# A gated cross-attention and mixture-of-experts kernel: how the last group's one-hot rows of the expert list are made, and in what order the list's small steps stand

## The diff under test

ScalarE makes the last group's `at_low` rows, from the place in a tile: the square of (place minus position) per unit, and then relu(code - code * square), which is the code where the square is 0 and 0 elsewhere. To this end the codes of the last half of the groups are positive now and those of the first half negative, each within N/2, and the decoding adds N/2 - 1 to the negative ones; it has four instructions for `idx` instead of five. VectorE makes all the rows of the last group but one (the seventh of eight), and multiplies them by their codes, ahead of its wait for the counts. After that wait the steps of the counts (counts, padded counts, running sum, starts) alternate with those of the last group's ranks. The silu table of ScalarE is loaded after its new work, and 14 instead of 18 spare matmuls follow the last ranks.

```diff
--- before.py
+++ after.py
@@ -110,6 +110,10 @@
         iota_p = sb("iota_p", [P, P, 2], F16, a)
         iota_t = sb("iota_t", [P, TILES, 2], F16, a)
         code = sb("code", [P, GROUPS, TOPK, G], F16, a)
+
+        code_last = sb("code_last", [P, 2, G], F32, a)
+        low_last = sb("low_last", [P, CU], F32, a)
+        apart = sb("apart", [P, CU, P], F32, a)
         pad_row = sb("pad_row", [P, 1], F32, a)
         negmean = sb("negmean", [P, 2, G], F32, a)
         negmean2 = sb("negmean2", [P, 2, G], F32, a)
@@ -153,10 +157,9 @@
         starts = sb("starts", [P, UNITS, NE], BF16, a)
         first = sb("first", [P, UNITS], F32, a)
         col = sb("col", [P, UNITS], F16, a)
-        sign = sb("sign", [P, TILES], F32, a)
+        lift = sb("lift", [P, TILES], F32, a)
         size = sb("size", [P, TILES], F32, a)
         none = sb("none", [P, TILES], F32, a)
-        shift = sb("shift", [P, TILES], F32, a)
         J = sb("J", [1, PAIRS], F32, a)
         nti = sb("nti", [P, NE], I32, a)
         nts = sb("nts", [P, NE], I32, a)
@@ -245,6 +248,8 @@
         rows_ready = sem("rows_ready")
         places_ready = sem("places_ready")
         low_ready = sem("low_ready")
+        apart_ready = sem("apart_ready")
+        last_low_ready = sem("last_low_ready")
         counts_ready = sem("counts_ready")
         tile_hot = sem("tile_hot")
         list_ready = sem("list_ready")
@@ -439,9 +444,11 @@
             gp.affine_select(out=tri[:], in_=tri[:], pattern=[[1, P]], compare_op=ALU.is_gt,
                              fill=0.0, base=0, channel_multiplier=-1)
 
-            gp.iota(code[:, 0:GROUPS // 2], [[G * P, GROUPS // 2], [0, TOPK], [P, G]], base=1, channel_multiplier=1, **exact)
-            gp.iota(code[:, GROUPS // 2:], [[-G * P, GROUPS // 2], [0, TOPK], [-P, G]], base=-1, channel_multiplier=-1, **exact)
-            gp.iota(pad_row[:], [[1, 1]], base=N + 1, channel_multiplier=1, **exact)
+            gp.iota(code[:, 0:GROUPS // 2], [[G * P, GROUPS // 2], [0, TOPK], [P, G]], base=-(N // 2), channel_multiplier=1, **exact)
+            gp.iota(code[:, GROUPS // 2:], [[G * P, GROUPS // 2], [0, TOPK], [P, G]], base=1, channel_multiplier=1, **exact)
+            gp.iota(code_last[:, 0], [[P, G]], base=N // 2 - G * P + 1, channel_multiplier=1, **exact)
+            gp.iota(code_last[:, 1], [[-P, G]], base=-(N // 2 - G * P + 1), channel_multiplier=-1, **exact)
+            gp.iota(pad_row[:], [[1, 1]], base=N - (N // 2 - 1), channel_multiplier=1, **exact)
             gp.iota(iota_e[:], [[1, NE]], base=0, channel_multiplier=0, **exact)
             gp.iota(iota_p[:], [[1, P], [0, 2]], base=0, channel_multiplier=0, **exact)
             gp.iota(iota_t[:], [[1, TILES], [0, 2]], base=0, channel_multiplier=0, **exact)
@@ -678,6 +685,17 @@
                     act.wait_ge(down_ready, 2 * j + t + 1 + DOWN0)
                     nc.scalar.mul(y[:, s % 2, t], Y[:, t, 0:D], xt[:, 2 * s + t, bass.ds(e + CW, 1)]).then_inc(y_ready, 1)
 
+
+            act.wait_ge(places_ready, GROUPS)
+            act.wait_ge(pool_consts, 4)
+            for u in range(CU):
+                nc.scalar.activation(apart[:, u], iota_p[:, :, 0], ACT.Square, bias=low_last[:, u:u + 1], scale=-1.0
+                                     ).then_inc(apart_ready, 1)
+            for u in range(CU):
+                act.wait_ge(apart_ready, u + 1)
+                last = nc.scalar.activation(at_low[:, (UNITS - CU + u) // 2, :, u % 2], apart[:, u], ACT.Relu,
+                                            bias=code_last[:, 0, u % G:u % G + 1], scale=code_last[:, 1, u % G:u % G + 1])
+            last.then_inc(last_low_ready, 1)
             nc.scalar.preload_act_table_set("silu_and_others")
             act.wait_ge(tables_ready, 1)
             e = act.value_load(pair_expert[0:1, 0:1], min_val=0, max_val=NE - 1)
@@ -968,57 +986,55 @@
             last_group = GROUPS - 1
 
             at_lows(last_group - 1, 0, 4)
+            at_lows(last_group - 1, 4, 8)
             share(last_group)
+            coded(last_group - 1)
             dve.wait_ge(counts_ready, 1)
 
             dve.wait_ge(ranks_ready, GROUPS)
+            dve.wait_ge(chosen, GROUPS)
+
             counted = mark(ts(nti[:], L[:, COUNTS:COUNTS + NE], float(PT - 1), None, ALU.add))
-            at_lows(last_group - 1, 4, 6)
+            own = own_ranks(last_group)
             after(counted)
 
             counted = mark(ts(nts[:], nti[:], PT.bit_length() - 1, 1, ALU.logical_shift_right, ALU.logical_shift_left))
-            at_lows(last_group - 1, 6, 8)
+            ranked = unit_ranks(last_group, own)
             after(counted)
             counted = mark(v.tensor_copy(ntf[:], nts[:]))
+            masked = low_bits(last_group, ranked)
             after(counted)
             counted = mark(v.tensor_tensor_scan(cum[:], one8[:], ntf[:], 0.0, ALU.mult, ALU.add))
-            coded(last_group - 1)
+            after(masked)
+
+            v.tensor_copy(low_last[:], low_i[:]).then_inc(places_ready, 1)
+            high_bits = mark(v.tensor_single_scalar(high[:], rank[:], P.bit_length() - 1, ALU.logical_shift_right))
             after(counted)
             begun = mark(tt(out=start[:], in0=cum[:], in1=ntf[:], op=ALU.subtract))
-            dve.wait_ge(chosen, GROUPS)
-            own = own_ranks(last_group)
             after(begun)
             begun = mark(tt(out=starts[:], in0=oh[:].rearrange("p g c t e -> p (g c t) e"),
                             in1=start[:].unsqueeze(1).to_broadcast([P, UNITS, NE]), op=ALU.mult))
-            ranked = unit_ranks(last_group, own)
             after(begun)
             begun = mark(v.tensor_reduce(first[:], starts[:], axis=AX.X, op=ALU.add))
-            masked = low_bits(last_group, ranked)
-            high_bits = mark(v.tensor_single_scalar(high[:], rank[:], P.bit_length() - 1, ALU.logical_shift_right))
-            low_places(last_group, masked)
+            after(high_bits)
             after(begun)
-            after(high_bits)
             after(mark(tt(out=col[:], in0=first[:], in1=high[:], op=ALU.add)))
             side = [P, CHUNK // 2, TILES, 2]
             for c in range(UNITS // CHUNK):
-                if c == UNITS // CHUNK - 1:
-                    at_lows(last_group, 0, CU)
-                    coded(last_group)
                 tt(out=at_tile[:, c * CHUNK // 2:(c + 1) * CHUNK // 2], in0=iota_t[:].unsqueeze(1).to_broadcast(side),
                    in1=col[:, c * CHUNK:(c + 1) * CHUNK].rearrange("p (u two) -> p u two", two=2).unsqueeze(2).to_broadcast(side),
                    op=ALU.is_equal).then_inc(tile_hot, 1)
 
             dve.wait_ge(list_ready, 1)
             listed = L[:, LIST:LIST + TILES]
-            upper = mark(ts(sign[:], listed, 0.0, -2.0, ALU.is_lt, ALU.mult))
+
+            lower = mark(ts(lift[:], listed, 0.0, float(N // 2 - 1), ALU.is_lt, ALU.add))
             empty = mark(ts(none[:], listed, 0.0, pad_row[:], ALU.is_equal, ALU.mult))
-            after(upper)
-            sized = mark(stt(out=size[:], in0=sign[:], scalar=1.0, in1=listed, op0=ALU.add, op1=ALU.mult))
+            after(lower)
+            lifted = mark(stt(out=size[:], in0=listed, scalar=1.0, in1=lift[:], op0=ALU.mult, op1=ALU.add))
             after(empty)
-            shifted = mark(stt(out=shift[:], in0=sign[:], scalar=-float(N // 4), in1=none[:], op0=ALU.mult, op1=ALU.add))
-            after(sized)
-            after(shifted)
-            stt(out=idx[:], in0=size[:], scalar=-1.0, in1=shift[:], op0=ALU.add, op1=ALU.add).then_inc(idx_ready, 1)
+            after(lifted)
+            tt(out=idx[:], in0=size[:], in1=none[:], op=ALU.add).then_inc(idx_ready, 1)
 
             empty = mark(ts(second_empty[:], L[0:1, LIST:LIST + TILES].rearrange("p (j t) -> p j t", t=2)[:, :, 1], 0.0, 16.0,
                             ALU.is_equal, ALU.mult))
@@ -1216,13 +1232,16 @@
                 last = mm(counts, ones[:], picks[:, GROUPS - 1, t], start=False, stop=(t == G - 1))
             last.then_inc(counts_ready, 1)
             ranks(GROUPS - 1)
-            keep_busy(18, W)
+            keep_busy(14, W)
 
             for u in range(UNITS):
                 if u % CHUNK == 0:
                     pe.wait_ge(tile_hot, u // CHUNK + 1)
                 if u % CU == 0:
-                    pe.wait_ge(low_ready, u // CU + 1)
+                    if u == UNITS - CU:
+                        pe.wait_ge(last_low_ready, 1)
+                    else:
+                        pe.wait_ge(low_ready, u // CU + 1)
                 last = mm(L[:, LIST:LIST + TILES], at_low[:, u // 2, :, u % 2], at_tile[:, u // 2, :, u % 2], start=(u == 0), stop=(u == UNITS - 1))
             last.then_inc(list_ready, 1)
             keep_busy(26, W)
```

## The computation

```python
x = x + tanh(g_xattn) * cross_attention(layernorm(x), ctx, ctx, lens)   # x: 4096 rows of 256
xf = layernorm(x)
logits = xf @ router_w.T                          # 8 experts
top_w, top_i = lax.top_k(softmax(logits), 2)      # each row goes to two experts
top_w = top_w / sum(top_w)
y_e = (silu(xf @ w_gate[e].T) * (xf @ w_up[e].T)) @ w_down[e].T    # hidden size 512
x = x + tanh(g_ffn) * sum over the two chosen e of top_w[e] * y_e
```

## The kernel as it stood

| what | value |
|---|---|
| time, median of 3 runs | 429.69 us (429.67 to 429.88) |
| profiled execution: its own time, its span | 430.38 us, 428.6 us |
| busy, share of the span | TensorE 96%, VectorE 73%, ScalarE 66%, GpSimd 64% |
| granted TensorE clock, mean | 0.993 |
| list stage, first count instruction to the first gather | 87.95 to 98.29 us of the span |

### Profiler output for the unedited kernel

The page is one execution under the profiler, slowest core; times in us unless marked ns, Lnnn a source line. Parts: engine busy times, 40 slices in busy tenths (PEclk is TensorE's granted clock), DMA queues, the critical chain, the costliest instruction groups (busy, mean ns, idle before and its releaser), DMA issues.

```text
span 428.6 us, 9918 instructions
## 1 busy us (share of the span) xinstructions
PE 412.2 (96%) x3249; PEld 376.8 (88%) x3249; DVE 314.3 (73%) x694; ACT 282.9 (66%) x569; POOL 275.6 (64%) x271
## 2 busy tenths in 40 slices
PE   8999899989899999999999999999999999999992
PEld 3887775545899999999999999999999999999991
DVE  6567999985677776777777767777777767777771
ACT  2477887413667677767677667777676777676771
POOL 7005746646177767667776776676777676677765
PEclk9999999999999999999999999999999999999997
DMA  6956867652867777633343334343334343333433
GB/s 185 350 161 200 280 203 248 225 176 70 298 152 162 157 177 164 156 50 57 55 74 51 62 50 61 52 64 73 50 50 62 52 71 64 50 53 59 65 63 65
DMA packets 34720, 50.52 MB, mean 118 GB/s; under 512 B 3878, under 2 KB 26055, under 8 KB 34695
## 3 DMA queue, kind: packets, MB, share of 16 engines
q0 software_dynamic: 13536, 19.46, 26.9%
q1 hardware_dynamic: 19815, 29.84, 22.2%
q10 hardware_dynamic: 1344, 0.92, 0.7%
HBM read 32.51 MB, written 17.70 MB: 117 GB/s over the span
## 4 chain that ended last, share of the span: by engine, by line
PE 45%; POOL 22%; issue 17%; DVE 7%; DMA 4%; ACT 3%; POOLq 1%; DVEq 0%; SPq 0%; ACTq 0%
POOL out_rows L516 15%; PE GT L1245 11%; PE UP L1245 10%; PE Y L1266 10%; POOL xt L504 7%; PE S L1120 3%; PE W L1095 3%; DMA out_rows<-y,idx 2%; PE O L1169 2%; PE XT L1236 2%; ACT ex L608 1%; DMA kr<-in_ctx_rows 1%; PE ET L1095 1%; DVE at_low L841 1%; PE W L1153 1%
## 5 line engine op out<-in xcount | busy, mean ns | idle before, releaser
L516 POOL DMA_INDIRECT out_rows<-y,idx x68 | 153.5, 2257 | 74.1 <-ACT y L679 60.6
L1038 DVE TENSOR_TENSOR gu<-raw,gu 128x1024 fp32r<-128x1024 f32 x70 | 85.8, 1225 | 65.1 <-ACT gu L655 62.9
L1245 PE MATMUL GT<-xtT,gu 128*128 128x256 f32 x828 | 113.3, 286 | 1.9 <-ACT hid L668 1.4
L1245 PE MATMUL UP<-xtT,gu 128*128 128x256 f32 x828 | 110.6, 283 | 0.0
L1245 PEld LDWEIGHTS GT<-xtT,gu 128*128 128x128 f32 x828 | 103.6, 191 | 4.2 <-ACT hid L668 1.7
L1245 PEld LDWEIGHTS UP<-xtT,gu 128*128 128x128 f32 x828 | 104.3, 192 | 0.0
L1266 PE MATMUL Y<-dn,hT 128*128 128x256 f32 x816 | 103.5, 283 | 0.0
L1266 PEld LDWEIGHTS Y<-dn,hT 128*128 128x128 f32 x816 | 100.4, 192 | 0.0
L504 POOL DMA_INDIRECT xt<-xn_rows,idx x76 | 77.2, 1015 | 29.9 <-issue 22.5
L655 ACT CAST gu<-raw 128x1024 fp32r x68 | 70.9, 1043 | 34.7 <-PE UP L1245 30.9
L1059 DVE TENSOR_TENSOR hid<-hid,UP 128x512 f32<-128x512 f32 x68 | 46.5, 684 | 9.9 <-PE UP L1245 9.9
(11 more groups left out here) (168 smaller groups left out, 392.8 us busy)
## 6 DMA issues: line engine op xcount, KB each, us to landing
raw<-in_weights SPq DMA_DIRECT2D x32, 384.0 KB
xn_rows<-pay SPq DMA_DIRECT2D x8, 528.0 KB, 3.3
xTg<-in_xT SPq DMA_DIRECT2D x8, 512.0 KB, 4.0
xg<-in_x SPq DMA_DIRECT2D x8, 512.0 KB, 6.0
out_rows<-xg SPq DMA_DIRECT2D x8, 512.0 KB, 4.0
xt<-xn_rows,idx POOLq DMA_INDIRECT x76
out_rows<-y,idx POOLq DMA_INDIRECT x68
kr<-in_ctx_rows SPq DMA_DIRECT2D x1, 308.0 KB
```

The lines of the kernel that those rows point to most:

```text
L516: gp.indirect_dma_start(out=out, out_offset=bass.IndirectOffsetOnAxis(ap=idx[:, 2 * j + t:2 * j + t + 1], axis=0), in_=y[:, j % 2, t, :], ...
L1038: return tt(out=out, in0=whole, in1=high.bitcast(F32), op=ALU.subtract)
L1245: last = mm(bank[:, h * PT:(h + 1) * PT], gu[:, pw, q, c, w, h * P:(h + 1) * P], xtT[:, b, px, c], start=(c == 0 and n == 0), stop=(c == D ...
```

## On the chip

The edit hardly moved the run time (-0.27%).

| | before | after |
|---|---|---|
| time, median of 22 runs each | 429.77 us | 428.69 us |
| ratio after to before, 95% interval | | 0.9973 (0.9964 to 0.9981) |
| span of the profiled execution | 428.6 us | 427.1 us |
| counts read to first gather issued | 87.95 to 98.29: 10.34 us | 87.90 to 96.73: 8.83 us |
| busy: TensorE, VectorE, ScalarE, GpSimd | 412.2, 314.3, 282.9, 275.6 us | 410.4, 312.6, 288.3, 277.9 us |

The kernel is faster by 0.27%. By the ratio that is 0.8 to 1.5 us; the list stage of the two traces is 1.51 us shorter. Three of the 22 executions before and one of the 22 after took over 435 us in a slower state, and all ratios here are of the other executions.

What follows compares the result with a forecast made beforehand. The prediction took VectorE's queue to bound the list stage: 1.30, 0.67 and 0.16 us leave it, less about 0.1 us, about 2.0 us in sum, with ScalarE just in time. Forecast 427.6 us, range 426.8 to 428.8.

Steps and rivals of the forecast that it cites:

- What bounds the stage: List stage: VectorE's queue sets the end, from counts to row numbers; TensorE's last 16 list matmuls and the gathers wait.
- The three terms that leave VectorE: VectorE's list chain loses last-group row instructions (1.30 us), the multiplication by codes (0.67 us) and a decoding step (0.16 us).
- The 0.1 us for the work moved ahead: Before the wait for the counts: filler moved ahead may end about 0.1 us after the counts are there.
- ScalarE just in time: List stage: ScalarE's 16 instructions, 0.3 us each, 4.8 us in all, end near 94.3 us; at_tile near 94.1 us.
- the rows from which the estimate was made: ScalarE profile rows: 0.21 us for 128x4 and 1.0 us for 128x1024, giving 0.3 us per new 128x128 instruction.
- the predicted sum: List stage: the savings on VectorE's chain, less filler possibly ending late, sum to about 2.0 us.
- The loop takes the gain over: Pair loop behind the list: TensorE busy almost throughout, so a shorter list moves everything after it forward by the same amount.
- The way to a slower kernel: ScalarE's instructions take 0.5 us each, rows come at 97.5 us, list ends 1 us later, time 430.5 us; slower: 0.05.

## Afterwards

### Why the prediction was right on the direction and about twice too large

**The main cause.** The list stage got shorter, and the pair loop behind it took most of the gain over. From the first count instruction to the first gather the stage took 10.34 us before and 8.83 us after, 1.51 us less: VectorE, rid of the last group's rows and with its steps in a new order, ends its fourth `at_tile` 1.83 us earlier, the decoding is 0.15 us shorter, and 0.47 us are lost because TensorE now waits for ScalarE's rows. The time fell by 0.27%, 0.8 to 1.5 us. The prediction had 427.6 us, in a range of 426.8 to 428.8; the measured 428.69 us lies just inside it, near the upper end. Over five variants of this stage the order of the lengths (one trace each) is the order of the times, though neighbouring intervals overlap:

| variant | counts to first gather, against before | time, ratio to before (95%) |
|---|---|---|
| rows by VectorE, new order and decoding | 9.67 us, -0.67 | 0.9983 (0.9974 to 0.9993) |
| rows by ScalarE, new order and decoding (the change) | 8.83 us, -1.51 | 0.9973 (0.9964 to 0.9981) |
| the same, rows written side by side | 8.75 us, -1.59 | 0.9968 (0.9956 to 0.9980) |
| the same, second step scaled by a constant | 8.34 us, -2.00 | 0.9957 (0.9944 to 0.9971) |
| rows by ScalarE, old order, new decoding | 10.93 us, +0.59 | 1.0028 (1.0015 to 1.0040) |

The time of the last row holds more than the list: four of its seven runs took 1.3 us longer than the other three, with a lower mean granted clock.

**What bounds the stage (right).** The prediction said that VectorE's queue sets the end of the list before. The chain of waits of the kernel before shows it: 91.73 us to 96.04 us in one piece on VectorE, with the last group's rows (0.61 + 0.69 us) ahead of the last `at_tile`.

**The three terms that leave VectorE (right in size).** The prediction took two instructions on rows (1.30 us), a multiplication by codes (0.67 us, less 0.1 us for work moved ahead of the wait) and one decoding step (0.16 us) off VectorE's chain. These lines of the chain before, beside those of the changed kernel, give the lengths:

```profile
87.95 0.17 DVE nti L975
...
95.31 0.73 DVE at_tile L1007
...
96.91 0.24 DVE sign L1013
```

Counted from the counts, the first `at_tile` starts 0.48 us earlier (3.78 us before, 3.30 after; the prediction had 0.57), the fourth ends 1.83 us earlier (8.09 and 6.26; the prediction had 1.87), and the decoding, from the sum read to the first gather, is 0.15 us shorter (1.38 and 1.23; the prediction had 0.16). The 0.1 us for the work moved ahead did not show: from the end of the last group's rank matmuls to the first count instruction there are 0.11 us before and 0.10 us after.

**ScalarE just in time (the step that failed).** The prediction put 0.3 us on each of ScalarE's 16 instructions, 4.8 us in all, by an estimate between 0.21 us for a 128x4 and 1.0 us for a 128x1024 instruction, and had the rows done just in time for TensorE. The eight Squares took 0.31 us each, but the eight Relus 0.40 us: 5.57 us from 89.36 to 94.93 us. So the term was 0.77 us too small, and the end of the list moved over to ScalarE. The sum is read 1.34 us after the fourth `at_tile` instead of 0.87 us, and 0.47 us of the 1.83 us are lost. What the rows from which the estimate was made do not show is operands: the weight copy takes no column, the exponential a constant scale, while the Relu takes a bias and a scale from a column of SBUF each. The ScalarE timeline of the kernel before does have a row with one column, the bias of a Square on 128x256:

```profile
82.29 0.49 ACT L594 ACTIVATE squares<-xg,negmean 128x256 f32<-128x256 f32 x1
```

A straight line between the two rows that were used gives 0.40 us for 256 elements, an estimate, and this row is 0.09 us above it. That the Squares of the change met the 0.3 us is in part luck: each lasts 0.39 us, one column included, and they start 0.31 us apart only because they overlap.

With the scale a constant and all else kept, the Relu took 0.31 us, TensorE no longer waited, the list was 2.00 us shorter than before, which is the predicted sum, and the time fell by 0.43% (0.29 to 0.56), 1.8 us. With the columns kept and the output written side by side, the Relus still came 0.40 us apart.

The Trainium skill, page "ScalarE: Activation LUTs", section "What ACT_TABLE_LOAD costs", says that an ACTIVATE with constant scale and bias takes 186 ns + 0.833 ns per element, that each column operand adds about 93 ns, and that ACTIVATEs back to back overlap by about 93 ns. By that page an estimate for 128 elements is 386 ns with one column and 479 ns with two. The traces agree for the Square with one column (388 ns) and for the Relu with two columns that writes side by side (478 ns); the Relu as changed took 524 ns. With the overlap off, the estimate for the 16 is 8 x (293 + 386) = 5.43 us, near the 5.57 us measured.

**The loop takes the gain over (right in the main, not in full).** The prediction moved everything behind the list forward by the same amount. The list is 1.51 us shorter, but counted from the counts the first GT matmul, with which the pair loop's work begins, starts 1.37 us earlier (16.80 us before, 15.43 after). With the constant scale 2.00 us become 1.54 (15.26 us). The first transposition shows what comes next (before, after, and with the constant scale):

```profile
102.53 0.66 PE L1276 MATMUL XT<-ident,xt 128*128 128x128 f32 x4
101.27 0.66 PE L1295 MATMUL XT<-ident,xt 128*128 128x128 f32 x4 [0.20 <-DMA xt<-xn_rows,idx]
100.83 0.66 PE L1295 MATMUL XT<-ident,xt 128*128 128x128 f32 x4 [0.52 <-DMA xt<-xn_rows,idx]
```

Before, it starts as soon as the spare matmuls in front of it are done; with the shorter lists TensorE waits 0.20 and 0.52 us there for the gathered rows. So 1.37 us of the forecast 2 us reach the pair loop in these traces, and the medians differ by 1.08 us. The trace before is of an execution of 430.38 us, 0.6 us above its kernel's median, and the one after of 428.83 us, 0.1 us above; where these tenths lie is not settled by these runs.

**The way to a slower kernel (real, for another reason).** The prediction named ScalarE's rows at 0.5 us an instruction. They were not that slow from one to the next, but with the old order of VectorE's steps, where the places come 2.1 us later, counted from the counts, the very same ScalarE work made the kernel slower than before: by 0.28% (0.15 to 0.40) over all seven runs, and by 0.4 to 0.6 us in the three with a mean clock of 0.994 (430.43 to 430.61 us against 430.01). In the length from the counts to the sum read, the two parts do not add up:

| | old order | new order |
|---|---|---|
| rows by VectorE | 8.96 us | 8.44 us |
| rows by ScalarE | 9.70 us | 7.60 us |

With VectorE's rows the new order is worth 0.52 us, with ScalarE's rows 2.10 us, since ScalarE's start, 2.10 us earlier, then moves the end of the list itself. The prediction counted on the early places (about 89.5 us, 89.33 measured), but gave the order of the steps no more than the 0.57 us that it saves on VectorE.

### What to carry to other kernels

Work that is moved from the bounding engine to an idle one pays only as far as the idle one ends in time: count its start (what it waits for), its price per instruction with its own operands, and the first reader, and give it its input as early as the bounding engine can. Here VectorE made the rows in 1.30 us and ScalarE in 5.57 us, and the move still paid 0.84 us since ScalarE works beside VectorE. The Trainium skill, page "ScalarE: Activation LUTs", section "Rules for kernel authors", advises VectorE for `relu`, by the time per element. The traces agree that VectorE is the faster at these rows, but here the whole gained by the slower engine. When a small instruction is sized from rows, take rows with the same kinds of operands, and replace a column by a constant where the algebra allows it.

### What the runs showed of the hardware that was not expected

A column operand for scale cost ScalarE 0.09 us in each 128x128 instruction: 0.402 us from one to the next with bias and scale as columns (3.22 us for 8), 0.310 us with the scale a constant (2.48 us for 8). Writing every other 2-byte element made one instruction longer by 46 ns (524 against 478 ns) but not the distance to the next one (0.402 against 0.398 us).

In the variant with ScalarE's rows and the old order, a TensorE wait of 1.90 us in the list was followed by a fall of the granted clock, 1.2 to 1.5 us after matmuls went on: it is 1.00 up to 98.00 us and 0.50, the level of 1.2 GHz, from 98.25 to 101.50 us. The Trainium skill, page "TensorE: Matmul & The Clock Gate", Part 1, says of the clock that "the default state is throttled, and activity releases the throttle". This trace agrees in that the clock fell behind an idle stretch and came back, at 1.00 from 102 us on, while matmuls ran. The 26 spare matmuls meant to keep TensorE busy took 7.46 us instead of 5.77 and held up the first transposition. This execution took 431.97 us, while three of the seven runs of this kernel, with a mean clock of 0.994, took 430.4 to 430.6 us. In the changed kernel's trace, with a wait of 0.28 us at the same place, the granted clock stayed at 1.00 in all stretches from 92 to 112 us. That the wait is the cause is not shown: the kernel with it kept its clock in three runs, and one of the 22 runs of the changed kernel (430.52 us, no trace) has a mean clock of 0.990 too.
